# Scan of a fused Mamba and mixture-of-experts kernel: steps 5 to 15, odd ones, stay in PSUM and are weighed and joined in pairs by VectorE

### Which function is being tuned?

```python
x_bc = jnp.einsum('bld,dn->bln', x, W_bc)
B_sel, C_sel = x_bc[..., :n], x_bc[..., n:]            # n = 16 states
A_bar = jnp.exp(delta[..., None] * A)
Bx = (delta * x)[..., None] * B_sel[:, :, None, :]
_, all_h = lax.associative_scan(_assoc_op, (A_bar, Bx), axis=1)   # h = A_bar * h + Bx along the tokens
y = jnp.sum(C_sel[:, :, None, :] * all_h, axis=-1)
return y + D_param * x
```

### What does the change do?

Steps 5, 9 and 13 (LEADS) of groups 1 to 7, and the steps two after each (7, 11, 15: `follows`), are no longer weighed by GpSimd. Their scan writes its result over its input in PSUM (`pb[:, at % 3, :]`). VectorE weighs them right behind the scan: a lead from PSUM into its row of `work`, a follower in place in PSUM. Behind the follower's product VectorE joins the two, from `work` and PSUM into the lead's row of `work`. TensorE has one y sum for such a pair, at the place of the lead's, so 13 per group as before. The steps 0 to 4, 6, 8, 10, 12 and 14 stay with GpSimd, without any join.

```diff
-PAIRED = (4, 9, 14)
+LEADS = (5, 9, 13)
...
-        s_second, s_pair = sem("s_second"), sem("s_pair")
+        s_lead, s_second, s_pair = sem("s_lead"), sem("s_second"), sem("s_pair")
...
+        def leads(at):
+
+            return at >= NS and at % NS in LEADS
+
+        def follows(at):
+
+            return leads(at - 2)
+
+        def alone(at):
+
+            return not leads(at) and not follows(at)
+
+        def summed(at):
+
+            return not follows(at)
+
+        def upto(kind, at):
+
+            return sum(kind(i) for i in range(at + 1))
...
-                            if at >= CR and paired(at - CR):
-                                e.wait_ge(s_second, pairs(at - CR))
+                            if at >= CR and leads(at - CR):
+                                e.wait_ge(s_lead, upto(leads, at - CR))
+                            elif at >= CR and follows(at - CR):
+                                e.wait_ge(s_second, upto(follows, at - CR))
                             elif at >= CR:
-                                e.wait_ge(s_prod, single(at - CR))
+                                e.wait_ge(s_prod, upto(alone, at - CR))
...
-                    if not paired(at):
+                    if alone(at):
                         weigh(at)
...
                 at = g * NS + n
-                if at >= 3:
+                if at >= 3 and leads(at - 3):
+                    e.wait_ge(s_lead, upto(leads, at - 3))
+                elif at >= 3 and follows(at - 3):
+                    e.wait_ge(s_pair, upto(follows, at - 3))
+                elif at >= 3:
                     e.wait_ge(s_scan, NS + at - 2)
                 spread(g, n, at % 3, s_bb, 0)
...
-                if paired(at):
+                if follows(at):
                     return
-                e.wait_ge(s_prod, single(at))
-                if paired(at + 1):
-                    e.wait_ge(s_pair, pairs(at + 1))
+                if leads(at):
+                    e.wait_ge(s_pair, upto(follows, at + 2))
+                else:
+                    e.wait_ge(s_prod, upto(alone, at))
...
-                if at >= PR and paired(at - PR):
-                    e.wait_ge(s_pair, pairs(at - PR))
-                elif at >= PR:
-                    e.wait_ge(s_ysum, single(at - PR))
-                e.tensor_tensor_scan(product_row(at), decay[:, n, :], pb[:, at % 3, :],
+                if alone(at) and at >= PR:
+                    e.wait_ge(s_ysum, upto(summed, at - PR))
+                e.tensor_tensor_scan(product_row(at) if alone(at) else pb[:, at % 3, :], decay[:, n, :], pb[:, at % 3, :],
                                      0.0, ALU.mult, ALU.add).then_inc(s_scan, 1)
...
-                e.tensor_tensor(product_row(at), product_row(at), c_row(at), ALU.mult).then_inc(
-                    s_second if paired(at) else s_prod, 1)
+                if leads(at):
+                    e.wait_ge(s_ysum, upto(summed, at - PR))
+                    e.tensor_tensor(product_row(at), pb[:, at % 3, :], c_row(at), ALU.mult).then_inc(s_lead, 1)
+                elif follows(at):
+                    e.tensor_tensor(pb[:, at % 3, :], pb[:, at % 3, :], c_row(at), ALU.mult).then_inc(s_second, 1)
+                else:
+                    e.tensor_tensor(product_row(at), product_row(at), c_row(at), ALU.mult).then_inc(s_prod, 1)
...
-                e.wait_ge(s_prod, single(at - 1))
-                e.wait_ge(s_second, pairs(at))
-                e.tensor_tensor(product_row(at - 1), product_row(at - 1), product_row(at), ALU.add).then_inc(s_pair, 1)
+                e.wait_ge(s_lead, upto(leads, at))
+                e.wait_ge(s_second, upto(follows, at))
+                e.tensor_tensor(product_row(at - 2), product_row(at - 2), pb[:, at % 3, :], ALU.add).then_inc(s_pair, 1)
...
-                    if paired(g * NS + n - 1):
-                        join(g * NS + n - 1)
                     scan(g, n)
-                    if paired(g * NS + n):
+                    if not alone(g * NS + n):
                         weigh(g, n)
+                    if follows(g * NS + n):
+                        join(g * NS + n)
```

More of the change, by code:

```diff
@@ L310, in c_row @@
             return c_ring[:, at % CR - 2, :] if at % CR >= 2 else work[:, at % CR, :]
-        def paired(at):
-            return at >= NS and at % NS in PAIRED
-        def pairs(at):
-            return sum(paired(i) for i in range(at + 1))
-        def single(at):
-            return at + 1 - pairs(at)
+        def leads(at):
[8 more added lines that the diff above has]
+            return sum(kind(i) for i in range(at + 1))
         def product_row(at):
@@ L849, in y_sum @@
                 at = g * NS + n
-                if paired(at):
+                if follows(at):
                     return
-                e.wait_ge(s_prod, single(at))
-                if paired(at + 1):
-                    e.wait_ge(s_pair, pairs(at + 1))
+                if leads(at):
+                    e.wait_ge(s_pair, upto(follows, at + 2))
+                else:
+                    e.wait_ge(s_prod, upto(alone, at))
                 if n == 0:
                     e.wait_ge(s_att, g + 1)
-                e.matmul(py, idf[:, :], product_row(g * NS + n), start=(n == 0), stop=(n == NS - 1))\
-                    .then_inc(s_ysum, 1)
+                e.matmul(py, idf[:, :], product_row(g * NS + n), start=(n == 0),
+                         stop=(n == NS - (2 if follows(g * NS + NS - 1) else 1))).then_inc(s_ysum, 1)
             def block_turn(l, b):
@@ L1303, in skip_in @@
             def skip_in(g):
-                e.wait_ge(s_ysum, single(g * NS + NS - 1))
+                e.wait_ge(s_ysum, upto(summed, g * NS + NS - 1))
                 e.scalar_tensor_tensor(out=yT, in0=xT[:, group(g)], scalar=cols[:, 1:2], in1=py,
```

### What did one profiled run look like?

How to read it: one execution, slowest core, us unless ns; L and a number is a source line. 1 busy time by engine, 2 the same in 40 slices (tenths; PEclk the granted TensorE clock), 3 DMA queues, 4 the chain that set the end, 5 groups by cost and what they waited for, 6 DMA issues and landing times.

```text
span 814.4 us, 15691 instructions
## 1 busy us (share of the span) xinstructions
PE 590.9 (73%) x4512; PEld 429.4 (53%) x4512; DVE 680.0 (83%) x1242; ACT 455.0 (56%) x825; POOL 512.7 (63%) x525
## 2 busy tenths in 40 slices
PE   3774046669989889798989911913499999999960
PEld 2442012236666556566667601902488878888740
DVE  6886689998888787987977758797999999999907
ACT  1768189748776567647554234860255455554525
POOL 2443077779888888888898910135556776767530
PEclk9755559899999999999999955555599999999995
DMA  8521342345444444443444361020111111111119
GB/s 219 188 82 55 118 91 92 113 117 133 135 123 121 122 122 124 121 127 114 132 112 112 102 169 38 27 78 1 32 41 42 54 45 44 48 46 49 43 46 277
DMA packets 69211, 78.40 MB, mean 96 GB/s; under 512 B 10896, under 2 KB 44150, under 8 KB 69136
## 3 DMA queue, kind: packets, MB, share of 16 engines
q1 hardware_dynamic: 54320, 57.32, 24.8%
q0 software_dynamic: 9216, 17.85, 8.0%
q10 hardware_dynamic: 5600, 2.24, 1.0%
HBM read 62.43 MB, written 15.99 MB: 96 GB/s over the span
## 4 chain that ended last, share of the span: by engine, by line
PE 39%; DVE 25%; POOL 12%; issue 11%; ACT 9%; DMA 4%; SPq 0%; DVEq 0%; POOLq 0%; ACTq 0%
PE po L902 7%; DVE work L1282 7%; PE pb L902 4%; PE pb L857 4%; POOL work L516 4%; PE ph L886 4%; PE ph L880 4%; POOL results L502 3%; POOL xrow L496 3%; PE ph L888 3%; PE ph L887 3%; DVE pb L1272 2%; ACT decay L638 2%; POOL arena L299 2%; DVE work L1059 2%
## 5 line engine op out<-in xcount | busy, mean ns | idle before, releaser
L502 POOL DMA_INDIRECT results<-res,pair_of x144 | 150.7, 1047 | 67.8 <-issue 34.8
L496 POOL DMA_INDIRECT xrow<-rows,row_of x144 | 148.7, 1033 | 43.5 <-issue 25.9
L1282 DVE TENSOR_TENSOR_SCAN work<-decay,pb 128x512 f32<-128x512 f32 x128 | 154.7, 1208 | 11.2 <-PE pb L857 11.0
L654 ACT ACTIVATE arena<-ph 128x512 f32<-128x512 f32 x144 | 86.3, 599 | 121.1 <-PE ph L888 120.3
L902 PE MATMUL po<-w2f,arena 128*128 x864 | 123.2, 286 | 0.1
L857 PE MATMUL pb<-work,idf 128*128 128x512 f32 x214 | 116.3, 633 | 2.6 <-POOL work L516 1.4
L886 PE MATMUL ph<-xrT,w1h 128*128 128x128 f16 x576 | 114.3, 223 | 0.1
L888 PE MATMUL ph<-xrT,w1l 128*128 128x128 f16 x576 | 113.4, 220 | 0.0
L887 PE MATMUL ph<-xrT,w1h 128*128 128x128 f16 x576 | 113.1, 220 | 0.0
L902 PEld LDWEIGHTS po<-w2f,arena 128*128 128x128 f32 x864 | 105.2, 192 | 2.3 <-issue 0.6
L838 PE MATMUL pb<-parts,pick 128*128 128x512 bf16 x128 | 50.6, 405 | 56.0 <-DVE work L1282 46.6
(11 more groups left out here) (219 smaller groups left out, 1266.6 us busy)
## 6 DMA issues: line engine op xcount, KB each, us to landing
work<-c_rows SPq DMA_DIRECT2D x64, 256.0 KB
c_ring<-c_rows SPq DMA_DIRECT2D x64, 256.0 KB
decay<-in_w SPq DMA_DIRECT2D x16, 256.0 KB, 3.4
w2f<-in_w SPq DMA_DIRECT2D x8, 512.0 KB, 7.1
rows<-rows SPq DMA_DIRECT2D x16, 256.0 KB, 2.2
decay<-results SPq DMA_DIRECT2D x16, 256.0 KB, 4.2
big<-results SPq DMA_DIRECT2D x16, 256.0 KB, 4.9
xrow<-rows,row_of POOLq DMA_INDIRECT x144, 3.1
```

What stands on the lines that cost most here:

```text
L496: e.indirect_dma_start(xrow[:, b % XR, :], None, rows_dram[l], bass.IndirectOffsetOnAxis(row_of[:, b:b + 1], 0)).then_inc(s_row[b % XR], 16)
L502: e.indirect_dma_start(res_dram[l], bass.IndirectOffsetOnAxis(pair_of[:, b:b + 1], 0), res[:, b % RR, :], None, bounds_check=NRES - 1, oob ...
L1282: e.tensor_tensor_scan(product_row(at), decay[:, n, :], pb[:, at % 3, :], 0.0, ALU.mult, ALU.add).then_inc(s_scan, 1)
```

### What were the times without the change?

| | us |
|---|---|
| median of 3 runs | 814.64 |
| lowest, highest | 813.89, 816.7 |
| the profiled execution | 816.14 |
| its span in the trace | 814.4 |
| VectorE busy | 680.0 |
| TensorE busy | 590.9 |
| GpSimd busy | 512.7 |
| ScalarE busy | 455.0 |

### What was expected?

GpSimd was taken to bound groups 3 to 6. Gains of 14.4 us there, 1.0 in group 2, 1.5 in group 7, less 1.5 in group 1, gave 15.4: 799; own scenario 795 to 805 (0.55), range 789 to 810.

### Did it help?

The edit saved 1.1% of the run time.

The changed kernel takes 805.8 us (median of 4 runs, 805.6 to 806.3), the kernel before 815.5 (median of 4, 813.9 to 816.7). The ratio is 0.9885, with a 95% interval of 0.987 to 0.990: 1.1% faster. The profiled execution took 806.26 us against 816.14, a gain of 9.9 where 15.4 was forecast. The likeliest value was 799: 805.8 lies outside the 795 to 805 of the forecast's own scenario, and inside the full range of 789 to 810, in its upper third.

What follows compares the result with a forecast made beforehand.

Steps and rivals of the forecast that it cites:

- The bound: Groups 3 to 6: GpSimd is full and sets the period; with the change it needs 40.4 us and stops being the bound.
- VectorE's sum: An 11-tick group on VectorE: 46.5 - 3.3 - 2.9 + 1.8 + 1.1 = 43.2 us, waits for TensorE left as they are.
- The price of an operand in PSUM: VectorE's products and joins reading PSUM: costed at nothing; the widest difference in the rows was 0.043 us each.
- Between VectorE's 43.2 and TensorE's 42.7 I take 42.8: Groups 3 to 6: period of 42.8 us, a gain of 3.6 in each of four groups, 14.4 together.
- The terms of TensorE's idling: TensorE per group: idle 0.4 us at step 8, 1 to 1.3 at 12, 0.4 to 0.5 at 2, 5, 15; about 2.5.
- The end: Last y sums wait for step 15's join, not GpSimd's product: 1.5 against 1.3 us behind the scan; costed at nothing.
- Group 1: Not bound by GpSimd; VectorE gets 2.1 us more, part hidden in waits for y sums: plus 1.5 us.
- Group 2: 10 ticks: join waits of 3.5 us go, 2.9 is added, and a little from TensorE: minus 1.0 us.
- Group 7 to the last scan: 16 ticks, bound by TensorE; its waits cover the added work: gain 0 to 3, minus 1.5 us.
- Rival 2: Groups 3 to 6: B rows held by joins idle TensorE, late block outputs hold VectorE; period 44.8, 810 us; chance 0.14.
- Rivals 1, 3, 4 and 5: Three loops unlock, 790 (0.16); PSUM operands cost more, 802 (0.04); in-place PSUM scan slower, 824 (0.05); no change, 814-816 (0.06).
- rival 4: VectorE's 42 scans writing the PSUM bank they read are slower; at 0.6 us each the time is 824; chance 0.05.

Runs made afterwards that it cites:

- the halved products: GpSimd's scan products over half their columns: in the kernel before 784.1 us (ratio 0.9621), in the changed kernel 805.5 us (0.9892).
- the first experiment: Kernel before with the scans of steps 4, 9 and 14 written to PSUM and VectorE's products reading them there: 812.2 us, ratio 0.9967.
- the all-SBUF run: Changed kernel with its new split, but all scans, products and joins in SBUF and B rows waiting for the scan only: 812.8 us, ratio 0.9968.
- the run without the last pair: Changed kernel with steps 13 and 15 of group 7 left to GpSimd: 804.2 us, ratio 0.9855.
- the late y sum: Changed kernel with the bank released by the follower's product and the pair's y sum behind its step's expert block: 805.2 us, ratio 0.9886.

### Why was the prediction right in its way and too large?

**The bound: right.** GpSimd set the period, and it doesn't now; the halved products show both. That the stretched products filled time ahead of a join that waited anyway is shown by the first experiment.

**VectorE's sum: right in every term but the last.** Forecast own work 43.2 - 3.6 = 39.6, measured 39.3. The 3.6 are the two longest waits for TensorE of group 4; with the short ones that group has 3.9, and 43.2 - 3.9 is 39.3 as well. No product stretched, no wait for GpSimd, 0.19 us behind a scan (336.29 to 337.60 is 1.31 us). The price of an operand in PSUM, 0 to 0.043 us by the rows, is 0 to 0.01: L1304 0.691, against 0.693 for the same step's product with two SBUF operands in the all-SBUF run. The rule of the Trainium skill's "VectorE: DVE Perf Modes", section on the TRN2 errata, gives 65 ns more for it, an estimate from the page's cycles. The trace doesn't agree: 0.691 against 0.693.

**The step that failed: "Between VectorE's 43.2 and TensorE's 42.7 I take 42.8".** Three things are wrong in it. The terms of TensorE's idling, as listed, add to 2.6 to 3.2 us, not 2.5; the trace has them at the steps named, with 4.0 in all. A period isn't between two engines' sums but at or above the longer, here 43.2: taking 42.8 was 0.4 too low. And the waits for TensorE were left as they are, where their mean went from 3.8 to 4.3, with 0.45 in two of the four groups for an instruction that starts late: together the other 0.6. In group 5, 39.3 + 4.2 + 0.45 is the measured 43.9. The four groups so gave 10.4 in place of 14.4 us: most of the miss.

**The end: "Nothing" was wrong.** I compared when the last row is ready (1.5 against 1.3 us behind the scan) and not how many y sums wait for it: the pair's sum stands at its lead's place, ahead of that of step 14, and both stood behind the join. From the last scan's end to `skip_in` it was 3.3 us, and is 4.9. Not all of these 1.5 us are the new order, since the granted clock fell to 0.50 in both profiles behind the last scan. In the first experiment, with the old order and a clock of 1.00, it is 2.6 us; in the run with group 1 left to GpSimd, with the new order and a clock of 1.00, it is 3.7. That makes the miss 1.0 us of order, and 0.5 by which the lower clock cost the new order more. The last y sum of the kernel before, at the lower clock, takes 1.73 us against 1.13 in the first experiment:

```profile
470.12 1.73 PE L857 MATMUL pb<-work,idf 128*128 128x512 f32 x2 [1.45 <-POOL work L516]
```

**The other groups.** Group 1: plus 1.5 forecast, 0.8 measured. That is partly luck: VectorE's own work there grew by 2.1 us (36.9 to 39.0), the forecast's term, and the kernel before had the 1.0 us of wait at a granted clock of 0.51. Another profile with the same group 1, that of the run without the last pair, has it at 42.5 us, plus 1.4. Group 2: minus 1.0, and 0.96 measured. Group 7 to the last scan: minus 1.5, and 0.9. Together with the four groups and the end, in these two profiles: 0.8 - 1.0 - 10.4 - 0.9 + 1.5 = -10.0, the span's fall of 9.9.

**The rivals.** Rival 2, a new wait in place of the old, had a period of 44.8 us (810 in all), the forecast 42.8 (799): the measured 43.8 and 805.8 lie about halfway. But its mechanism, B rows held by joins, is not what sets the period: releasing them changed nothing, nor did the late y sum. Its other half, block results that come late to VectorE, is nearer: these waits went from 2.2 to 3.0 us in a group. Rivals 1, 3, 4 and 5 didn't happen; of rival 4, a scan in place in PSUM takes 9 ns more than one into SBUF, 0.4 us for all 42.

**What I didn't see at all** is that the joins could be left out. I costed them as unchanged, and they were worth 15 us: VectorE is the bound once GpSimd is relieved, and a join trades 0.8 us of it for 0.86 of an engine that then has 4 us to spare.

### To carry to other kernels

When a full engine is relieved, a first estimate of the new period is the longest engine's own list plus the waits it already had for its neighbours; here that fell 0.6 us short in 43.8. Add these up on that engine alone, and don't average engines. Then ask which of its remaining instructions were put there to spare the engine that has slack now. A wait that an engine shows is not yet a cost: TensorE's waits for joins went away in the 11-tick groups of one run, and the time stayed. And look at the granted clock before a difference of 1 us between two profiles is put down to an edit.

### What did the runs show of the hardware?

- Whether a VectorE product with two SBUF operands meets one of GpSimd is a matter of where both fall in time. In the kernel before, with 13 GpSimd products in each group, two of VectorE's three were stretched to 1.9 to 2.3 us in groups 3 to 6 and none in group 2, though GpSimd was busy 89% of it. With ten, one of six was stretched in each of groups 3 to 6, always that of step 7.
- GpSimd's indirect DMAs are stretched beside such VectorE instructions too. In the changed kernel, where only `dx` has two SBUF operands on VectorE, all 66 fetches from 173 to 470 us take 0.95 to 1.00 us; before they took up to 1.45. Two of its sends, begun within 0.05 us of a `dx` product, take 1.54 us (278.04 and 365.88) where the median is 1.02, and `dx` takes its shortest, 0.68. Three others, begun as close (234.45, 321.93, 409.71), take 1.02, and there it is `dx` that takes 0.75 to 0.76.
- The 0.45 us of late start stick to a place in VectorE's list. In the changed kernel they stand at the product of step 5 in group 4 (294.11) and the join of step 11 in group 5 (354.90), and at the same two in the all-SBUF run and four other runs with a list as long up to there. With other leads one stands at a join of group 1 (171.33), without joins at a product of group 7. The rows give no other engine as releaser. The cause wasn't tried and stays open.
- TensorE's granted clock differs between executions over the same instructions: 0.51 and 1.00 at the opening of group 1 (the kernel before and the first experiment), 0.50 and 1.00 behind the last scan (the changed kernel and the run with group 1 left to GpSimd). It is worth 1.0 and 1.2 us there.
